# One written-out pipeline for the third layer's normalizing and the fourth layer's row map, and distinct nodes in the empty lanes

## What was changed

The two pipelines become one, written out over t = 0, 1, 2, ... with each engine's pieces in a fixed order, and the fill records of the lists name distinct nodes, 9 apart. The row map's PSUM is halved to one buffer (banks 6 and 7), so the transposes for it can have banks 4 and 5 while `turn_back` keeps 0 to 3. The columns `ztf` are stored batch by batch (`zt`), so that a batch's columns lie where its own rows will be written.

```
+PAD_STEP = 9
+def batch(body, b):
+    if 0 <= b < NB:
+        body(b, b % 2, min(SB, T - b * SB))
...
-        ztf = ZT[:, 0:KC * NPAD].rearrange("p (k n) -> p k n", k=KC)
+        own_out = flat_src[:, 0:SB * D].rearrange("p (j d) -> p j d", d=D)
+        def node_rows_psum(nt):
+            return psf[:, 512 * 6:512 * 6 + nt * D].rearrange("p (t d) -> p t d", d=D)
+        def zt(b, k, n):
+            if isinstance(b, int):
+                o = b * SB * HW + k * min(SB, T - b * SB) * P
+                return ZT[:, o:o + n]
+            return ZT[:, bass.ds(b * (SB * HW) + k * (SB * P), n)]
...                                          (scalar engine)
-            batches(act, bn_relu_and_norm)
-            root_3(NB - 1, 0, 1)
-            normalize_3(NB - 2, 1, SB)
-            normalize_3(NB - 1, 0, 1)
+            def node_columns(b, q, nt):
+                wait(act, sem["xT_psum"], b + (XB[3] + 1))
+                wait(act, sem["y_psum"], b + (YB[3] - 1))
+                for k in range(KC):
+                    nc.scalar.copy(xT[:, q, k, 0:nt * P], ps[:, 4 + k, 0:nt * P]).then_inc(sem["xT_sbuf"], 1)
...
-            staggered(act, copy_xT(3, "y_psum", YB[3]), relu_rows)
+            batch(bn_relu_1, 0)
+            batch(bn_relu_1, 1)
+            for t in range(NB + 1):
+                batch(node_columns, t - 1)
+                batch(bn_relu_1, t + 2)
+                batch(root_3, t)
+                batch(normalize_3, t)
+                batch(relu_rows, t - 1)
...                                          (tensor engine)
-            each_batch(turn_back)
-            pe.wait_ge(sem["back_used"], NB)
-            each_batch(node_rows)
+                pe.wait_ge(sem["xT_sbuf"], b * 2 + (XS[3] + 2))
+                pe.wait_ge(sem["y_used"], b + YB[3])
+                y = node_rows_psum(nt)
...
+            batch(turn_back, 0)
+            for t in range(NB + 1):
+                batch(node_columns, t - 1)
+                batch(turn_back, t + 1)
+                batch(node_rows, t - 1)
...                                          (vector engine)
+            dve.wait_ge(sem["consts"], 6)
+            link(v.tensor_scalar(mv[:, 0, 0:1], lane_no[:, :], 5.0 * PAD_STEP, None, ALU.mult))
             for rec in (meta_src, meta_dst):
                 link(v.memset(rec[:, 0:5, :], 0.0))
-                v.memset(rec[:, 0:5, 1], NO_EDGE).then_inc(sem["zeroed"], 1)
+                link(v.memset(rec[:, 0:5, 1], NO_EDGE))
+                v.tensor_scalar(rec[:, 0:5, 0], iota[:, 0:5], float(PAD_STEP), mv[:, 0, 0:1], ALU.mult, ALU.add).then_inc(sem["zeroed"], 1)
...
-            staggered(dve, back, rows_2)
-            batches(dve, node_rows)
+            def products(b, nt, out, vector, total):
+                for j in range(nt):
+                    t = b * SB + j
+                    ins = v.scalar_tensor_tensor(out[:, j, :], tile_of(ht[:, :, 0:D], b, j), 1.0, bc[:, vector, :],
+                                                 ALU.mult, ALU.mult, accum_out=total[:, t:t + 1])
+                h_step(b, ins)
...
+            for t in range(NB + 2):
+                batch(back, t)
+                batch(node_rows, t - 2)
+                batch(rows_2, t)
+                if t - 2 < NB - 1:
+                    batch(own_products, t - 2)
```

More of the change, by code:

```diff
@@ L809, in _ @@
         def _(act):
[L810 to L817, removed]
             def copy_pay(columns):
@@ L1056, in lin2b @@
                 for m in range(KC):
-                    nc.scalar.activation(ztf[:, m, nodes(b, nt * P)], ps[:, 4 + 2 * q + m, 0:nt * P], ACT.Identity,
+                    nc.scalar.activation(zt(b, m, nt * P), ps[:, 4 + 2 * q + m, 0:nt * P], ACT.Identity,
                                          bias=col[:, L2B2 + m:L2B2 + m + 1]).then_inc(sem["z_sbuf"], 1)
@@ L1064, in bn_relu_0 @@
                     part = rows.rearrange("p (g k n) -> p g k n", k=KC, n=n)[:, :, m, :]
-                    nc.scalar.activation(ztf[:, m, nodes(b, nt * P)].rearrange("p (g n) -> p g n", n=n), part, ACT.Relu,
+                    nc.scalar.activation(zt(b, m, nt * P).rearrange("p (g n) -> p g n", n=n), part, ACT.Relu,
                                          bias=mv[:, m, 6:7], scale=mv[:, m, 5:6]).then_inc(sem["bn_applied"], 1)
@@ L1069, in bn_relu_1 @@
                 for m in range(KC):
-                    part = ztf[:, m, nodes(b, nt * P)]
+                    part = zt(b, m, nt * P)
                     nc.scalar.activation(part, part, ACT.Relu, bias=mv[:, m, 6:7],
@@ L1261, in turn_list @@
                     mm.then_inc(sem["list_psum"], 1)
[L1263 to L1285, removed]
             def columns_out(b, q, nt, rhs, w0, batch0):
@@ L1524, in lin2b @@
                 pe.wait_ge(sem["bn_applied"], (b + 1) * KC)
-                columns_out(b, q, nt, lambda k: ztf[:, k, nodes(b, nt * P)], KC, ZB["2b"])
+                columns_out(b, q, nt, lambda k: zt(b, k, nt * P), KC, ZB["2b"])
             each_batch(lin2b)
@@ L2235, in rows_2 @@
                 one_over(3, back_last, b, norms(3)[:, q], nt, b + (ROWS[2] - 1))
-            staggered(dve, back, rows_2)
[L2238 to L2247, removed]
+            h_step = norm_steps("h_step", 2)
@@ L2248, in node_rows @@
+            def products(b, nt, out, vector, total):
                 for j in range(nt):
                     t = b * SB + j
[L2250 to L2253, removed]
-                    ins = v.scalar_tensor_tensor(other_out[:, 0, j, :], row, 1.0, bc[:, 2, :], ALU.mult, ALU.mult,
-                                                 accum_out=s2[:, one])
@@ L2260, in _, with own_products @@
+            def own_products(b, q, nt):
+                products(b, nt, own_out, 1, s1)
+            for t in range(NB + 2):
[4 more added lines that the diff above has]
+                    batch(own_products, t - 2)
+            dve.wait_ge(sem["h_step"], 2 * NB)
             v.tensor_scalar(s1[:, :], s1[:, :], col[:, AB:AB + 1], None, ALU.add).then_inc(sem["s1_ready"], 1)
```

52 lines of the change are left out of this document (32 added, 20 removed).

## The program it belongs to

```
def _bn_relu(h, gamma, beta):                       # statistics over all nodes
    hn = (h - mean) * jax.lax.rsqrt(var + BN_EPS)
    return jax.nn.relu(hn * gamma + beta)
...
    h = _bn_relu(h @ W1 + b1, g1, be1)
    h = _bn_relu(h @ W2 + b2, g2, be2)              # third layer ends
x = _layernorm(x + h, axis=-1)
...
    h = lrelu(node_features @ w_W + w_b)            # fourth layer: its row map
    e_ij = concat([h[tgt], h[nbr], edge_h]) @ a_W + a_b
    alpha = softmax of e_ij over the edges of one tgt
    out = segment_sum(alpha * h[nbr], tgt)          # then lrelu, add, layernorm
```

## Where the time went without the edit

| | us |
|---|---|
| median of 3 runs | 5448.18 |
| lowest, highest | 5441.41, 5450.98 |
| profiled execution, its own time | 5451.48 |
| span in the profile | 5449.7 |
| first to last instruction of the two pipelines (L1071 to L2260) | 4178.89 to 4328.2 |
| first gather of the fourth layer | 4332.42 |
| last gather of the fourth layer | 5392.45 |

### One profiled run, no edit

The page is one execution under the profiler, slowest core; times in us unless marked ns, Lnnn a source line. Parts: engine busy times, 40 slices in busy tenths (PEclk is TensorE's granted clock), DMA queues, the critical chain, the costliest instruction groups (busy, mean ns, idle before and its releaser), DMA issues. The chain is left out here.

```text
span 5449.7 us, 60773 instructions
## 1 busy us (share of the span) xinstructions
PE 3103.2 (57%) x13489; PEld 2459.9 (45%) x13489; DVE 3612.6 (66%) x11634; ACT 1589.9 (29%) x4876; POOL 3887.5 (71%) x4055
## 2 busy tenths in 40 slices
PE   5777776233333433545555466566666577667666
PEld 4555554133333333444444344444443455555554
DVE  9999998455555555666666555555555567777776
ACT  4222221000000000000000122222225367777775
POOL 7777777777777776777777577777771177777774
PEclk9999998566565565676676778877877788998887
DMA  4222222077777776777777533333331233333334
GB/s 113 76 72 76 76 77 71 19 213 223 221 220 225 221 220 192 215 215 214 216 214 215 159 105 105 105 105 104 106 104 32 67 104 108 112 110 110 112 110 73
DMA packets 307825, 740.58 MB, mean 136 GB/s; under 512 B 88393, under 2 KB 116253, under 8 KB 307491
## 3 DMA queue, kind: packets, MB, share of 16 engines
q0 software_dynamic: 230160, 629.44, 40.4%
q1 hardware_dynamic: 77331, 107.50, 6.4%
HBM read 689.24 MB, written 47.41 MB: 135 GB/s over the span
## 5 line engine op out<-in xcount | busy, mean ns | idle before, releaser
L2022 DVE TENSOR_TENSOR ACC<-ps,ACC 128x256 f32 x2352 | 999.1, 425 | 778.5 <-PE ps L1392 509.8
L783 POOL DMA_INDIRECT ZT<-table,meta_dst x832 | 807.9, 971 | 437.6 <-DMA table<-ZT 184.5
L1392 PE MATMUL ps<-ZT_parts,xT_parts 128*128 128x256 f32 x3136 | 699.6, 410 | 520.2 <-DMA ZT_parts<-table,meta_src 275.1
L716 POOL DMA_INDIRECT rec_src<-ZT x800 | 777.8, 972 | 259.2 <-issue 238.4
L783 POOL DMA_INDIRECT ZT<-table,meta_src x784 | 745.4, 951 | 275.7 <-issue 157.0
L783 POOL DMA_INDIRECT ZT_parts<-table,meta_dst x784 | 748.7, 955 | 252.7 <-issue 163.4
L783 POOL DMA_INDIRECT ZT_parts<-table,meta_src x784 | 748.2, 954 | 239.0 <-issue 161.9
L1392 PEld LDWEIGHTS ps<-ZT_parts,xT_parts 128*128 128x128 f32 x3136 | 667.3, 320 | 549.3 <-DMA ZT_parts<-table,meta_src 288.1
L1419 PE MATMUL ps<-ZT,xT 128*128 128x256 f32 x1664 | 516.7, 455 | 202.6 <-DVE X L2337 180.2
L1392 PE MATMUL ps<-ZT,xT 128*128 128x256 f32 x1568 | 503.2, 491 | 144.4 <-DMA ZT<-table,meta_src 144.4
L1392 PEld LDWEIGHTS ps<-ZT,xT 128*128 128x128 f32 x1568 | 400.1, 258 | 250.6 <-DMA ZT<-table,meta_src 164.0
(11 more groups left out here) (450 smaller groups left out, 5538.1 us busy)
## 6 DMA issues: line engine op xcount, KB each, us to landing
ACC<-in_edge_attr SPq DMA_DIRECT2D x200, 240.0 KB
ZT<-table,meta_dst POOLq DMA_INDIRECT x832
rec_src<-ZT POOLq DMA_INDIRECT x800
ZT_parts<-table,meta_src POOLq DMA_INDIRECT x784
ZT_parts<-table,meta_dst POOLq DMA_INDIRECT x784
ZT<-table,meta_src POOLq DMA_INDIRECT x784
table<-meta_dst SPq DMA_DIRECT2D x24, 512.0 KB
table<-meta_dst SPq DMA_DIRECT2D x47, 256.0 KB
```

What stands on the lines that cost most here:

```text
L716: pool.indirect_dma_start(rec_src, bass.IndirectOffsetOnAxis(ap=rec_of[0][:, c:c + 1], axis=0), pay_src[:, c, :], None).then_inc(scattered ...
L783: pool.indirect_dma_start(slot(s), None, rows, bass.IndirectOffsetOnAxis(ap=ids[:, s, 0:1].bitcast(I32), axis=0)).then_inc(gathered[s // G ...
L1392: mm = nc.tensor.matmul(o, chosen, part, start=(i == 0), stop=(i == len(parts) - 1))
L2022: v.tensor_tensor(dst, slot_sum(j), dst, ALU.add).then_inc(sem["added"], 1)
```

## Timing with the edit

Run time went down by 0.77%.

| | before | after |
|---|---|---|
| median, us | 5450.59 (6 runs) | 5406.97 (6 runs) |
| ratio after to before, 95% interval | | 0.9923, 0.991 to 0.9935 |
| profiled execution: own time, span | 5451.48, 5449.7 | 5406.3, 5404.5 |
| first relu to start of the last `s1` operation | 149.3 | 120.6 |
| first relu to first gather of layer 4 | 153.5 | 123.2 |

The account below looks back on a forecast made before the run. DVE was taken to set the merged pipeline's pitch. Gains of 21.7 us (stage) and 10.5 (empty lanes) less 0.6 (front) made 31.6 off 5451.48, so 5419.9, or 5416.6 against the median; range 5403 to 5435.

Parts of the forecast that it names:

- 125 to 131: Expected length in us of the merged stage, first relu to last s1 operation, in the profile after.
- Pitch: DVE's time per full batch in the merged pipeline: 9.44 us, with bounds 8.6 and 10.35.
- Start and end: DVE's waits while the merged pipeline fills: about 7.3 us; behind the stage nothing was to change.
- the ring: Row map, relu, leaky relu over one PSUM buffer: 6.6 us at 2.4 GHz, 8.7 partly slow, 10.35 at 1.2.
- PE's clock: PE idles about 2.9 us before each row map, so part of each runs at 1.2 GHz, 6.0 us.
- B: Rival: PE's loop sets the pitch, all row maps at 1.2 GHz, 10.35 us a batch; 5428 us total; chance 0.14.
- C: Rival: PE stays at 1.2 GHz throughout, 12.5 us a batch with hand-overs; 5445 to 5452 us total; chance 0.05.
- The empty lanes: Last 25 gather slots: distinct nodes load like full slots, removing three DMA waits, 10.5 us; bounds 0 and 13.8.
- rival A: The tail doesn't move because the 25 slots are slow for another reason; 5427 us total; chance 0.10.
- The front: Writing the distinct fill records costs 0.6 us on DVE at the front; bounds 0 and 1.5.
- D: Rival: single PSUM buffer and PE order close into one ring, 14.3 us a batch; 5475 us total; chance 0.03.
- E: Rival: DVE's sixteen long operations each have a 0.15 us gap, 2.4 us a batch; 5445 us total; chance 0.04.

Follow-up runs that it names:

- written-out kernel: Kernel before, old fill, pipelines still one after the other, but DVE's and ACT's batches written out with constant indices instead of register loops: ratio 0.9999.
- early load: Changed kernel with DVE's load of the next batch's tile numbers placed ahead of the s1 products: ratio 0.9921 to the kernel before, stage 118.6 us.
- kernel with two buffers: Changed kernel with two PSUM buffers for the row map and one for turn_back: ratio 0.9925 to the kernel before, stage 117.7 us.

## Afterwards

### Why the prediction was right, point by point

**The bound.** That DVE sets the pitch of the merged pipeline held: no idle time ahead of the leaky relu in the steady part, and the pitch doesn't move with the buffers. The direction and the mechanism were right in both parts; the sum was 12 us short of the medians' difference and 13.6 short of the spans' (45.2). At a gain of 43.6 us the result stands near the edge of the range, which began at a gain of 45.6. The 13.6 us are, in the order of the run: front 1.3, stage 7.0, stores 1.6, gathers 1.4, tail 1.5, and 0.8 behind the last read, which I had held fixed and not traced. The stage at 120.6 us also lies outside the 125 to 131 that I had named as its sign. The terms of it:

**Pitch: the term that was mis-sized most.** I had 9.44 us and it is 8.83, over 12 batches and the short one some 7 us. 0.27 of the 0.61 are the register arithmetic in the rows I took from a loop (4.58 against 4.31, shown by the written-out kernel). 0.15 is the second products' step wait, which isn't there. 0.08 is the load, 0.61 us on average where I had the 0.69 of one row. The last 0.1 is that small operations overlap: the leaky relu starts 0.09 us behind the start of a 0.17 us operation, and the copy and the inverting likewise. I had added such durations where the start-to-start times count. My lower bound of 8.6 was not reached; it takes off the load and one step wait, not both as I wrote (that would be 8.45).

**Start and end.** I had 7.3 us of idle time, 3.2 ahead of the second inverting and 3.8 ahead of the first leaky relu. Measured are 2.83, none, and then 2.36 and 2.04 at the end, 7.2 in all. The sum was right by accident. I let the first row map run wholly at 1.2 GHz, and in the profile it did not: PE rose at about 4192 and all four tiles took 1.03. The waits at the end I had not seen. Batch 12 has one tile, and behind it there is no batch to add, so DVE's last turns are short and PE's ring over the one buffer shows:

```profile
4278.31 0.37 PE L1541 MATMUL ps<-bias,ones 128*128 128x256 bf16 x1 [3.34 <-DVE ZT L2256]
...
4287.72 0.27 PE L1541 MATMUL ps<-bias,ones 128*128 128x256 bf16 x1 [1.67 <-DVE ZT L2256]
```

From row map to row map the ring takes 9.4 us where three of four tiles ran at 1.2 GHz (4278.31 to 4287.72; I wrote 8.8 in what I expected of the early load). The next time round, at 2.4 GHz, it takes 6.6 (4286.35 to 4292.98 on DVE), as forecast. The kernel with two buffers has 1.4 us of waits there instead of 4.4.

**PE's clock.** Right as a mechanism, for every second batch: idle time of 2.7 us ahead of the row map, and a row map partly at 1.2 GHz, 5.6 us where I had 6.0. In the batches between, the idle time was half as long and the row map took 3.9 us, which I had not seen coming. Rivals B and C fall: the clock stayed at 0.84. In B's case all four tiles of every row map are slow; here it is none (the batch at 4233.99) to three (the one at 4278.31).

**The stores.** A gain I had not counted, 1.6 us: the first gather stood 4.2 us behind the last `s1` operation and stands 2.6 behind it now. In the other ten profiles with the merged pipeline it stands 2.8 to 3.5 behind. The last store, before and after:

```profile
4329.90 0.35 SPq L630 DMA_DIRECT2D table<-ZT  x1
```

```profile
4299.04 0.35 SPq L646 DMA_DIRECT2D table<-ZT  x1
```

SP issued batch 11's stores 0.63 us apart (4326.99, 4327.62, 4328.24 before), and they start at the copy of batch 11. That copy now stands ahead of the `s1` products, not behind them, 3.0 us ahead of the last copy instead of 1.5. So SP is through with batch 11 when the last copy (4298.70) releases the last store, which goes out 0.3 us behind it. Before, it went out 1.8 us behind (4328.13 to 4329.90).

**The empty lanes.** Forecast 10.5 us, measured 12.0 by the last read, 12.6 by the kernel with the fill alone. The mechanism was right and is shown with one, two, five and 26 nodes; rival A falls. The size was off by 1.5 us: by the three waits the last read would stand 4.3 us behind the last issue, and it is 2.8. So the waits that the trace puts down to DMA were not all that the backlog cost. From the read at 5365.45 to the last one there are 41.8 us before, and between the same reads 30.4 now (5332.46 to 5362.81): 11.4 of the 12.0 were lost there, in three groups of eight slots. The two waits on DMA that are left, 0.79 and 0.37, I had at nothing. Which operations between the reads lost the rest is not traced.

**The front.** My 0.6 us can't be seen: the first relu stood at 4178.89 before and 4178.21 after. The profiles of kernels with the changed front and the merged pipeline have it anywhere from 4170.28 to 4180.54.

**Gathers of layer 4.** Held fixed at 1060.0, they took 1058.6.

**Rivals D and E.** No ring of 14.3 us arose. DVE's long operations have no gap of 0.15 each behind them: four products start every 0.35 us though each shows 0.42. The Trainium skill (VectorE: DVE Perf Modes, The DRAIN you can't avoid) has each operation wait until the one before has emptied; if so, a turn could not be shorter than the sum of its durations. The trace disagrees: less the gap at the load, the turn is 8.82 - 0.61 = 8.2 us, and the durations shown sum to 8.5. The same section goes on that an operation that is not held starts earlier, which my prediction left out; the products' 0.35 us from start to start agree with that.

### What to carry over

When an idle engine becomes the bound, take its pace from start-to-start times of the code as it will be issued, not from durations or from a loop with register indices: what such gaps cost is hidden as long as the engine waits, and counts once it doesn't. Lanes that must read something and whose value is dropped should name different rows; five distinct ones in turn were enough here. Judge a DMA stage by its GB/s against the pace of the issues, not by its busy share.

### What the runs showed of the hardware

128 reads of one 1028-byte row by an indirect DMA took 1.64 us with node 3000, some 13 ns each; two rows, named by two and three lanes in turn, kept the issue pace of 1.27 us with the engines shown 0.99 busy. A load of four numbers from SBUF into DVE's registers was hardly hidden by moving it ahead of independent work: DVE stood idle for 0.54 to 0.74 us ahead of its user, and after the move for 0.23 to 0.59 ahead of work that doesn't need it, and the pitch fell by 0.08. And equal code ahead of the stage began it up to 10 us apart in time, between chips and between runs on one (4170.28 and 4179.22 on the same chip), while the stage itself took 119.2 to 120.9 us each time. What the start depends on is open.
